# A Fourier-mixing layer and a quantised feed-forward layer: the transform split into even and odd frequencies

## The diff under test

For a frequency f, the table's row e + 512 is the row e times (-1)^f. The weights are therefore folded once: `We` is the sum and `Wo` the difference of their upper and lower halves, even frequencies are made from `We` and odd ones from `Wo`, each with 512 terms in place of 1024. The table has half its rows, with its columns ordered even first. The inverse gives two halves of 512 columns, an even and an odd part; the row is their sum and their difference, which `x2` now forms in three steps. The factor 2/1024 goes into the triangular matrices. GpSimd's pass that scaled x ahead of the residual is gone; its factor and offset (`rp1`, `nmn`, now kept for each x buffer) are applied in `x2`. The carry product of a tile comes one step later, after the next tile's projection for k. The first eight weight jobs move in between the loads of Wq and Wv, with a second buffer for `qn` and `qsd`. In GpSimd's `wq_scale` the job's last step gets a semaphore of its own, `s_qs`.

```diff
@@ -29,16 +29,17 @@
 def host_consts():
     if _CONST_CACHE:
         return _CONST_CACHE
-    e = np.arange(1024, dtype=np.int64)
-    f = np.arange(513, dtype=np.int64)
-    ef = np.outer(e, f)
-    mc = ((256 - ef + 512) % 1024) - 512
-    ms = ((-ef + 512) % 1024) - 512
+
+    e = np.arange(512, dtype=np.int64)
+    f = np.concatenate([np.arange(0, 512, 2), np.arange(1, 512, 2)]).astype(np.int64)
+    fc = np.concatenate([f, [512]])
+    mc = ((256 - np.outer(e, fc) + 512) % 1024) - 512
+    ms = ((-np.outer(e, f[1:]) + 512) % 1024) - 512
     mc[mc == -512] = 0
     ms[ms == -512] = 0
-    MF = np.concatenate([mc, ms[:, 1:512]], axis=1).astype(np.int16)
+    MF = np.concatenate([mc, ms], axis=1).astype(np.int16)
     t = np.arange(128)
-    U = (t[:, None] <= t[None, :]).astype(np.float16)
+    U = ((t[:, None] <= t[None, :]) * (2.0 / 1024.0)).astype(np.float16)
     _CONST_CACHE.update(MF=MF, U=U)
     return _CONST_CACHE
 
...
@@ -102,15 +103,18 @@
 
     with contextlib.ExitStack() as scope1:
         S1 = lambda n, s, d=F32: scope1.enter_context(nc.sbuf_tensor(n, s, d))
-        F16b = S1("f16b", [128, 8 * D], F16)
-        W16a = S1("w16a", [128, 8 * D], F16)
-        wraw = [S1(f"wraw_{i}", [128, D]) for i in range(3)]
+        F16b = S1("f16b", [128, 4 * D], F16)
+        We = [S1("we_0", [128, 4 * D], F16)]
+        Wo = [S1("wo_0", [128, 4 * D], F16)]
+        wf = [S1(f"wf_{i}", [128, 2, D]) for i in range(2)]
+        qnp = S1("qnp", [128, D], F16)
     WgT = SB("wgT", [128, 8 * DFF], F16)
 
     with contextlib.ExitStack() as scopeA:
         SA = lambda n, s, d=F32: scopeA.enter_context(nc.sbuf_tensor(n, s, d))
         G16 = {k: SA(f"g16_{k}", [128, 8 * D], F16) for k in "kqv"}
-        A16 = SA("a16", [128, 8 * D], F16)
+        A16 = SA("a16", [128, 8 * 512], F16)
+        wf.append(SA("wf_2", [128, 2, D]))
         x_sb = [SA(f"x_{i}", [128, D]) for i in range(NXA)]
         xln = [SA(f"xln_{r}", [128, D], F16) for r in range(2)]
         xlnT = [SA(f"xlnT_{r}", [128, 8, 128], F16) for r in range(2)]
@@ -121,7 +125,8 @@
         qT = [SA(f"qT_{i}", [128, 8, 128], F16) for i in range(2)]
         with contextlib.ExitStack() as scopeP:
             SP_ = lambda n, s, d=F32: scopeP.enter_context(nc.sbuf_tensor(n, s, d))
-            W16b = SP_("w16b", [128, 8 * D], F16)
+            We.append(SP_("we_1", [128, 4 * D], F16))
+            Wo.append(SP_("wo_1", [128, 4 * D], F16))
             angb = [SP_(f"angb_{r}", [128, D]) for r in range(2)]
             mfs = [SP_(f"mfs_{r}", [128, D], I16) for r in range(4)]
         fv = [SA(f"fv_{r}", [128, D], F16) for r in range(2)]
...
@@ -381,10 +397,20 @@
 
     def x2(v, t):
         i = t % NXA
+        ev, od = inv_dst(t)[:, 0:512], inv_dst(t)[:, 512:1024]
+        x = x_sb[i]
+        x3 = x[:].rearrange("p (h n) -> p h n", h=2)
         v.wait_ge(s_inv, t + 1)
-        v.wait_ge(s_xa, t + 1)
-        v.scalar_tensor_tensor(x_sb[i][:], inv_dst(t)[:], INV_N2, x_sb[i][:], ALU.mult,
+        v.wait_ge(s_xln, t + 1)
+        v.wait_ge(s_rs, 4 * t + 4)
+        v.scalar_tensor_tensor(x3, x3, rp1[:, i:i + 1],
+                               ev.unsqueeze(1).broadcast_to((128, 2, 512)), ALU.mult,
                                ALU.add).then_inc(s_x2, 1)
+        v.wait_ge(s_x2, 3 * t + 1)
+        v.scalar_tensor_tensor(x[:, 0:512], x[:, 0:512], nmn[:, i:i + 1], od, ALU.add,
+                               ALU.add).then_inc(s_x2, 1)
+        v.scalar_tensor_tensor(x[:, 512:1024], x[:, 512:1024], nmn[:, i:i + 1], od, ALU.add,
+                               ALU.subtract).then_inc(s_x2, 1)
 
     def ffn_vector(v):
         def hmul(t, j):
...
-        for ki, h_w in enumerate((h_wk, h_wq, h_wv)):
-            for ec in range(8):
-                i = ki * 8 + ec
-                if i >= 3:
-                    sp.wait_ge(s_w16, i - 2)
-                sp.dma_start(wraw[i % 3][:], h_w[ec * 128:(ec + 1) * 128, :]).then_inc(s_wraw[i % 3], 16)
-            if ki == 0:
-                xload(0)
-                xload(1)
-                sp.wait_ge(s_sin, 8)
-                for ec in range(8):
+
+
+        def wload(i):
+            ki, c = divmod(i, 4)
+            if i >= 3:
+                sp.wait_ge(s_wo, i - 2)
+            src = (h_wk, h_wq, h_wv)[ki].rearrange("(h e) d -> e h d", h=2)
+            sp.dma_start(wf[i % 3][:], src[c * 128:(c + 1) * 128, :, :]).then_inc(s_wf[i % 3], 16)
+
+        for i in range(4):
+            wload(i)
+        xload(0)
+        xload(1)
+        for j in range(NPRE):
+            wload(4 + j)
+            qload(j)
+            if j == 1:
+                sp.wait_ge(s_sin, 4)
+                for ec in range(4):
                     sp.dma_start_transpose(
                         A16[:].rearrange("p (k n) -> p k n", k=8)[:, :, ec * 128:(ec + 1) * 128],
                         F16b[:, ec * D:(ec + 1) * D]).then_inc(s_aT, 16)
-        qload(0)
-        qload(1)
+            if j >= 2:
+                qtrans(j - 2)
+                qstore(j - 2)
         xlT(0)
         xlT(1)
-        for j in range(NPRE):
+        for j in range(NPRE - 2, NPRE):
             qload(j + 2)
...
-        def stats_xa(t):
+        def ln_scale(t):
             i = t % NXA
             g.wait_ge(s_bn, 3 * t + 3)
             if t >= 1:
                 g.wait_ge(s_xln, t)
-                g.wait_ge(s_xa, t)
             g.tensor_scalar(vtmp[:], mv[:, 1:2], 1e-5, None, ALU.add).then_inc(s_rs, 1)
             g.wait_ge(s_rs, 4 * t + 1)
             g.tensor_tensor(rsn[:], vtmp[:], mhalf[:], ALU.pow).then_inc(s_rs, 1)
             g.wait_ge(s_rs, 4 * t + 2)
-            g.tensor_scalar(nmn[:], mv[:, 0:1], rsn[:], -1.0, ALU.mult,
+            g.tensor_scalar(nmn[:, i:i + 1], mv[:, 0:1], rsn[:], -1.0, ALU.mult,
                             ALU.mult).then_inc(s_rs, 1)
-            g.tensor_scalar(rp1[:], rsn[:], 1.0, None, ALU.add).then_inc(s_rs, 1)
-            g.wait_ge(s_rs, 4 * t + 4)
-            g.wait_ge(s_xln, t + 1)
-            g.tensor_scalar(x_sb[i][:], x_sb[i][:], rp1[:], nmn[:], ALU.mult,
-                            ALU.add).then_inc(s_xa, 1)
+            g.tensor_scalar(rp1[:, i:i + 1], rsn[:], 1.0, None, ALU.add).then_inc(s_rs, 1)
...
         def evac_g(n):
             s.wait_ge(s_gpe, n + 1)
             kn, dc = "kqv"[n // 8], n % 8
-            s.copy(G16[kn][:, dc * D:(dc + 1) * D], PSA[n % 3][:]).then_inc(s_g, 1)
+            s.copy(by_half(G16[kn][:, dc * D:(dc + 1) * D]),
+                   PSA[n % 3][:].rearrange("p (g h f) -> p g h f", g=2, h=2)).then_inc(s_g, 1)
 
         for ec in range(4):
             s.dma_start(mfs[ec][:], h_mf[ec * 128:(ec + 1) * 128, :]).then_inc(s_mf[ec], 16)
         s.wait_ge(s_const, len(ACT_CONSTS) + 1)
-        for ec in range(8):
+        for ec in range(4):
             s.wait_ge(s_ang, 2 * ec + 2)
             s.activation(F16b[:, ec * D:(ec + 1) * D], angb[ec % 2][:], ACT.Sin).then_inc(s_sin, 1)
-            if ec + 4 < 8:
-                s.dma_start(mfs[ec][:], h_mf[(ec + 4) * 128:(ec + 5) * 128, :]).then_inc(s_mf[ec], 16)
         for n in range(24):
             evac_g(n)
+            if n == 7:
+                normx(0)
             if n == 11:
-                normx(0)
-            if n == 15:
                 normx(1)
...
-        def wcast(i):
-            ki, ec = i // 8, i % 8
-            W16 = W16b if ki == 1 else W16a
-            v.wait_ge(s_wraw[i % 3], 16 * (i // 3 + 1))
+        def wfold(i):
+            ki, c = divmod(i, 4)
+            r = ki % 2
+            v.wait_ge(s_wf[i % 3], 16 * (i // 3 + 1))
             if ki == 2:
                 v.wait_ge(s_gpe, 8)
-            v.tensor_copy(W16[:, ec * D:(ec + 1) * D], wraw[i % 3][:]).then_inc(s_w16, 1)
+            v.tensor_tensor(We[r][:, c * D:(c + 1) * D], wf[i % 3][:, 0, :], wf[i % 3][:, 1, :],
+                            ALU.add).then_inc(s_we, 1)
+            v.tensor_tensor(Wo[r][:, c * D:(c + 1) * D], wf[i % 3][:, 0, :], wf[i % 3][:, 1, :],
+                            ALU.subtract).then_inc(s_wo, 1)
 
         v.wait_ge(s_u, 16)
-        v.tensor_scalar(r16[:], u16[:], -1.0, 1.0, ALU.mult, ALU.add).then_inc(s_r16, 1)
-        for ec in range(8):
+        v.tensor_scalar(r16[:], u16[:], -1.0, INV_N2, ALU.mult, ALU.add).then_inc(s_r16, 1)
+        for ec in range(4):
             r = ec % 2
-            v.wait_ge(s_mf[ec % 4], 16 * (ec // 4 + 1))
+            v.wait_ge(s_mf[ec], 16)
             if ec >= 2:
                 v.wait_ge(s_sin, ec - 1)
-            v.tensor_scalar(angb[r][:], mfs[ec % 4][:], PI_HI, None, ALU.mult).then_inc(s_ang, 1)
+            v.tensor_scalar(angb[r][:], mfs[ec][:], PI_HI, None, ALU.mult).then_inc(s_ang, 1)
             v.wait_ge(s_ang, 2 * ec + 1)
-            v.scalar_tensor_tensor(angb[r][:], mfs[ec % 4][:], PI_LO, angb[r][:], ALU.mult,
+            v.scalar_tensor_tensor(angb[r][:], mfs[ec][:], PI_LO, angb[r][:], ALU.mult,
                                    ALU.add).then_inc(s_ang, 1)
```

(141 more changed lines are left out.)

## The computation

```python
def attn(x, Wq, Wk, Wv):                 # x is layer-normalised, D = 1024
    q, k, v = x @ Wq.T, x @ Wk.T, x @ Wv.T
    fk = rfft(k); fk = fk / (abs(fk) + 1e-8)
    fq = rfft(q); fq = fq / (abs(fq) + 1e-8)
    fkv = cumsum(fk * rfft(v), axis=-2)  # along the sequence of 2048
    return x + irfft(fkv * conj(fq), n=D)

x = x + attn(layernorm(x), Wq, Wk, Wv)
# ffn: inputs and weights quantised to FP4 in blocks of 16, DFF = 2816
x = x + ffn(layernorm(x), w_gate, w_up, w_down)
```

## The kernel as it stood

| what | us |
|---|---|
| time, median of 3 runs | 3025.04 (3024.07 to 3026.58) |
| the profiled execution: its own time, and its span | 3005.43, 3003.9 |
| busy in the span: TensorE, VectorE, ScalarE, GpSimd | 2867.4, 2579.3, 990.9, 651.9 |
| chain of waits, share of the span: TensorE, VectorE | 70%, 8% |
| windows, 1200 to 3004 (feed-forward): TensorE busy, VectorE busy | 1789.96, 1589.08 |

### Its profile

How to read it: one execution, slowest core, us unless ns; L and a number is a source line. 1 busy time by engine, 2 the same in 40 slices (tenths; PEclk the granted TensorE clock), 3 DMA queues, 4 the chain that set the end, 5 groups by cost and what they waited for, 6 DMA issues and landing times.

```text
span 3003.9 us, 44152 instructions; the slowest of 8 cores (2992.3 to 3003.9 us)
## 1 busy us (share of the span) xinstructions
PE 2867.4 (95%) x13688; PEld 1339.2 (45%) x13688; DVE 2579.3 (86%) x3778; ACT 990.9 (33%) x1059; POOL 651.9 (22%) x787
## 2 busy tenths in 40 slices
PE   6789999999999996999999999999999999999998
PEld 2334444444444442444444444444444444444443
DVE  4589999999999966888888988888888988898885
ACT  3366666667666661111111111111111111111110
POOL 0255555555455540000000000000000000000000
PEclk9999999999999997999999999999999999999999
DMA  8667766667777755232222232322232232322321
GB/s 248 136 155 176 172 154 158 147 149 172 155 166 170 161 134 177 72 72 76 71 69 78 65 76 71 70 75 72 70 78 70 71 78 63 77 70 71 75 65 44
DMA packets 566057, 325.38 MB, mean 108 GB/s; under 512 B 519104, under 2 KB 519104, under 8 KB 564800
## 3 DMA queue, kind: packets, MB, share of 16 engines
q1 hardware_dynamic: 544944, 241.81, 37.2%
q0 software_dynamic: 19728, 78.65, 6.7%
q10 hardware_dynamic: 1152, 2.10, 0.2%
HBM read 127.96 MB, written 78.64 MB: 69 GB/s over the span
## 4 chain that ended last, share of the span: by engine, by line
PE 70%; DVE 8%; issue 8%; ACT 6%; POOL 5%; DMA 3%; SPq 0%; DVEq 0%; ACTq 0%; POOLq 0%
PE psd L501 20%; PE psa L480 20%; PE psa L483 20%; PE psa L902 7%; PE psa L938 2%; POOL uu L654 2%; ACT uu L728 1%; DVE qbm L221 1%; POOL q L663 1%; DVE w L832 1%; PE psa L891 1%; ACT uu L739 1%; ACT uu L737 1%; ACT uu L735 1%; ACT nn L743 1%
## 5 line engine op out<-in xcount | busy, mean ns | idle before, releaser
L480 PE MATMUL psa<-wgT,xqT 128*128 128x512 f16 (+1 forms) x3072 | 1088.7, 362 | 21.3 <-DVE hf L397 15.1
L483 PE MATMUL psa<-wuT_sb,xqT 128*128 128x512 f16 (+1 forms) x3072 | 1085.3, 362 | 0.0
L344 ACT ACTIVATE sil<-psa 128x512 f32<-128x512 f32 (+1 forms) x384 | 215.5, 562 | 1412.7 <-PE psa L483 1406.7
L501 PE MATMUL psd<-wdT_sb,hqT 128*128 128x512 f16 x2816 | 620.3, 380 | 4.8 <-DMA hqT<-hq 4.8
L480 PEld LDWEIGHTS psa<-wgT,xqT 128*128 128x128 f16 x3072 | 301.2, 98 | 339.6 <-issue 27.0
L483 PEld LDWEIGHTS psa<-wuT_sb,xqT 128*128 128x128 f16 x3072 | 301.2, 98 | 316.2 <-issue 3.6
L501 PEld LDWEIGHTS psd<-wdT_sb,hqT 128*128 128x128 f16 x2816 | 276.0, 98 | 325.5 <-issue 8.1
L311 POOL DMA_DIRECT2D out<-xr x64 | 39.7, 620 | 1236.6 <-DVE xr L418 1216.4
L397 DVE TENSOR_TENSOR hf<-sil,psa 128x512 f32<-128x512 f32 (+1 forms) x384 | 245.2, 638 | 45.9 <-ACT sil L344 45.6
L938 PE MATMUL psa<-a,wT 128*128 128x512 f16 x1008 | 229.5, 381 | 12.6 <-DMA wT<-w 12.6
L229 DVE TENSOR_TENSOR hn<-hf,hiv 128x1024 f16<-128x1024 f32 (+1 forms) x192 | 218.3, 1137 | 20.7 <-DVE hiv L227 0.9
(11 more groups left out here) (86 smaller groups left out, 3149.9 us busy)
## 6 DMA issues: line engine op xcount, KB each, us to landing
x<-x SPq DMA_DIRECT2D x64, 512.0 KB, 5.8
x2spill<-x POOLq DMA_DIRECT2D x64, 512.0 KB, 6.3
xr<-x2spill SPq DMA_DIRECT2D x64, 512.0 KB, 3.4
out<-xr POOLq DMA_DIRECT2D x64, 512.0 KB, 3.0
qraw<-wu SPq DMA_DIRECT2D x22, 512.0 KB, 4.9
qraw<-wg SPq DMA_DIRECT2D x22, 512.0 KB, 5.0
qraw<-wd SPq DMA_DIRECT2D x16, 512.0 KB, 4.9
wuT<-qT SPq DMA_DIRECT2D x22, 256.0 KB, 2.8
```

What stands on the lines that cost most here:

```text
L344: s.activation(sil[n % 3][:, 0:w], PSF(n)[:, 0:w], ACT.Silu).then_inc(s_sil, 1)
L480: pe.matmul(PSF(n)[:, 0:w], xqT[r][:, kk, :], WgT[:, kk * DFF + o: kk * DFF + o + w], start=(kk == 0), stop=(kk == 7))
L483: mm = pe.matmul(PSF(n)[:, 512:512 + w], xqT[r][:, kk, :], WuT[:, 8 * o + kk * w: 8 * o + (kk + 1) * w], start=(kk == 0), stop=(kk == 7))
L501: mm = pe.matmul(PSD[:, hh * 512:(hh + 1) * 512], hqT[r][:, gk, :], WdT[:, gk * D + hh * 512: gk * D + (hh + 1) * 512], start=(gk == 0), s ...
```

## A guess before measuring

VectorE was taken to set the pace of the tiles at least as much as TensorE. Prologue -28, tiles +16 and end -2 sum to -14 us, thus 3011 us, expected between 2972 and 3050.

## On the chip

The kernel now needs 0.77% less time.

The changed kernel took 2999.59 to 3004.50 us against 3024.07 to 3026.58 us, a ratio of 0.9923 (95% interval 0.9900 to 0.9945), so about 23 us less. The profiled executions are closer together: 2999.59 us against 3005.43. A second comparison, on another chip, gave 0.9988 (0.9962 to 1.0014), about 3003 us against 3006. Executions in which the cores of one die ran longer at a lower granted clock are left out of these times and of all that follow. The kernel before ran at 3024 to 3027 us in the first comparison, at 3005.43 us in its own profiled execution and, apart from one run, at 3004 to 3011 us in the later ones. So some 18 of the first 23 us are in no trace, and what they come from stays open. What the traces show, and what the rest of this text explains, is a kernel about 6 us faster.

What follows compares the result with a forecast made beforehand.

Steps and rivals of the forecast that it cites:

- TensorE's saving as slack: Attention tiles: eight fewer matmuls (1.7 us) and the moved carry product (0.7 us) leave TensorE slack, no time saved.
- A tile's price: Attention tiles: each costs about +0.25 us, over 64 tiles +16 us.
- x2: VectorE's residual step: two more half-width steps, about 0.6 us each, with a wait: +1.35 us per tile.
- the last step of z: VectorE, L822: without GpSimd's full-width pass over x, which delays it, 0.4 us come back.
- qn: VectorE product that meets GpSimd's uu sum: freed of the earlier delay, more often goes first, worth about 0.5 us.
- the wait for the norms nn: Attention tiles: 0.2 us of waiting for nn is absorbed.
- The reason for z and qn: VectorE: GpSimd's pass over x delays z, and through that delay qn more often meets the uu sum.
- The prologue: Weight jobs run among the weight loads: VectorE done near 95 us, first k near 123 instead of 152: -28 us.
- The end: The last inverses, at the kernel's end, give 2 us.

Runs made afterwards that it cites:

- the repetition: The changed kernel as it is, run again beside the kernel before on another chip: ratio 0.9988 (0.9962 to 1.0014), about 3003 us against 3006.

## Looking back

### Why the prediction was right in direction, and where its terms were off

The forecast was 3011 us, 14 us less, made of an earlier start (-28 us, read at kq, the first normalised k), slightly dearer tiles (+16 us) and a cheaper end (-2 us). The first comparison gave 23 us less, the two traces 5.8 us less, the repetition a ratio of 0.9988 (0.9962 to 1.0014), in which the direction can't be told. The terms as the traces measure them add up to -5.8 us, less than half of the forecast. None of them explains why the first comparison came out larger than the forecast, so it is in part luck that the forecast time lies near the measured one.

**The main cause of the outcome.** Half the inverse products were taken from an engine that did not pace the tiles, and the sum and difference that replaced them were given to the one that did. VectorE was busy for 275.5 of 300 us before and 277.9 after, and what is left is mostly short waits between its own steps. TensorE lost eight matmuls of about 0.22 us a tile, 1.7 us in 15.4, and got nothing for it. Moving the carry product alone removed TensorE's 27 us of waiting ahead of it in 39 tiles, and the kernel's time was 0.9991 (0.9981 to 1.0001) of the time before. Leaving the two new VectorE steps out of the changed kernel, on the other hand, took 78.5 us off the span (3001.6 to 2923.1 us). What small gain there is comes from the prologue: the first tile reaches the residual 19.1 us earlier, the next 62 take 11.1 us longer, the rest 2.2 us longer.

**TensorE's saving as slack: right.** The forecast said that TensorE's shorter work would become idle time and not a shorter tile. That was the step that set the sign of the tiles' term, and both of those runs bear it out. The clock shows it once more. In the profiled execution of the changed kernel TensorE's granted clock was 0.89 of full in the mean from 300 to 600 us, and 0.81 from 460 to 600 us, which is neither of its two levels (1.2 and 2.4 GHz); what made it fall is not shown. A window of this stretch (busy us and instructions of TensorE, its weight loads, VectorE, ScalarE, GpSimd; then clock, DMA share, GB/s):

```profile
490.00:520.00 30.00, 30.00 (x116) 12.36 (x115) 27.85 (x44) 19.19 (x18) 14.36 (x14) 0.81 0.64 152
```

TensorE was busy without a gap there, VectorE as much as elsewhere, and the tiles came about 15.6 us apart, as they did at a clock of 1.00. In the repetition the clock was 0.98 in both stretches, and 62 tiles took 977.5 us against 975.1. So the slower clock cost nothing.

**A tile's price, +0.25 us forecast, +0.18 measured.** The terms, from the groups of the two traces, per tile: x2 +1.55 us (forecast +1.35), the last step of z -0.40 (forecast -0.4), qn -0.78 (forecast -0.5), the wait for the norms nn -0.25 (forecast -0.2). Two terms were not forecast, and cancel: qsd, a step on 64 block scales, -0.28 (476 to 194 ns) and the sum in w +0.28 (418 to 702 ns). The sum is +0.12 us, or +0.22 with the 0.1 us that the second step of x2 waits for the first. That it came out near the forecast is in part luck: the steps of x2 cost 0.2 us more than forecast and qn gave 0.28 more.

**The reason for z and qn: too narrow.** The forecast said that the pass over x on GpSimd delays VectorE, and that without it the delays go. The means hide that the delays come in some tiles only. Of the 39 tiles from 300 to 900 us, 18 had a long last step of z (1.2 to 1.3 us, the others 0.43) and 16 a long qn (2.8 to 3.4 us, the others 1.23 or, for narrower slices, 0.96); most tiles took about 14.3 or about 17 us. In the changed kernel no z and no qn is long, and nearly every tile takes 15.4 to 15.9 us (durations ns min/median/max; z and qn before, then after):

```profile
L822 DVE TENSOR_TENSOR z<-zx x39: 426/427/1304, 304.6 to 893.2; 128x511 f16<-128x511 f16 x39
L229 DVE TENSOR_TENSOR qn<-qraw,qinv x39: 958/1226/3355, 308.2 to 896.4; 128x1024 f16<-128x1024 f32 x35, 128x768 f16<-128x768 f32 x4
```

```profile
L885 DVE TENSOR_TENSOR z<-zx x39: 426/427/427, 307.7 to 899.7; 128x511 f16<-128x511 f16 x39
L833 DVE TENSOR_TENSOR qn<-qraw,qinv x38: 959/1226/1226, 310.3 to 886.7; 128x1024 f16<-128x1024 f32 x34, 128x768 f16<-128x768 f32 x4
```

So the change put 1.5 us of x2 into every tile, and took away some 2.7 us of meetings in about every second one. In the trace before, the two meetings look like this (timeline, start us, us):

```profile
505.17 1.19 POOL L649 TENSOR_SCALAR x<-x,rp,nmn 128x1024 f32<-128x1024 f32 x1 [1.39 <-ACT xln L691]
...
505.33 1.30 DVE L822 TENSOR_TENSOR z<-zx 128x511 f16<-128x511 f16 x1
...
508.60 2.35 POOL L654 TENSOR_TENSOR uu<-uu 128x1022 f32<-128x1022 f32 x1 [2.24 <-ACT uu L728]
...
508.82 3.22 DVE L229 TENSOR_TENSOR qn<-qraw,qinv 128x1024 f16<-128x1024 f32 x1
```

A step of 0.43 us takes 1.30 and ends 0.27 us behind the pass; one of 1.23 us takes 3.22 and ends 1.09 us behind the uu sum, GpSimd's part of the magnitudes. VectorE's step does most of its work behind GpSimd's end: it waits for it rather than slowing down. The Trainium skill, page "SBUF — State Buffer", section "SBUF: two separate sides", says that VectorE, in a step with two inputs in SBUF, and GpSimd share one pair of ports, held as an exclusive lock for a whole instruction by whichever starts first; these four lines agree. But with the pass put back into the changed kernel, z took 448 ns and qn 1236, so the meetings had ended with the pass in place. What shifts VectorE's products away from GpSimd's work there is most likely the two added steps of x2. With the pass gone and those two steps left out as well, z took 426 ns and qn 1332, so they were not needed either. Moving the carry product alone had not ended the meetings (z 825 ns, qn 1895). The shorter inverse is in both of the other kernels, and was not put in by itself. The size was right; that the pass was the single cause was not.

**The prologue, -28 us forecast, -18 measured.** This is the term that was mis-sized. The forecast had VectorE done near 95 us and the first kq near 123. VectorE's last step of the first eight weight jobs ended at 103 us, as the last weights only landed at 96, and the first kq came at 134. The forecast counted no wait for the loads among which these jobs run. But SyncE's queue issued each load behind a store that waited for a transpose of 8 to 9 us, so that the weight loads came about 10 us apart. That wait is only a part of it. With these stores issued one job later, the first kq came 4.7 us earlier on the slowest cores, but 1.9 us in the mean of all eight, and then VectorE's folding steps, 2.9 us in place of 1.2 where they met a step of GpSimd, were the limit. With the weight jobs back behind the folding, the weights landed at 61 us, the first kq came at 127.3 us (123.3 in place of 130.9 in the mean of eight cores) and the time was 2993 us, the lowest with the whole computation. So the interleaving, on which the forecast rested its gain, takes about 7 us away; what part of the 7 us each wait has stays open.

What gives the earlier start is then the rest, worth some 25 us (first kq at 127.3 in place of 151.9 us). The chain before shows one part of it (start, us, what):

```profile
59.24 24.78 PE psa L891 x114
84.14 0.87 issue
85.00 1.25 ACT xln L691
86.42 1.19 POOL x L649
87.61 1.90 POOL q L663
89.61 1.23 DVE qbm L221
...
94.33 1.94 POOL q L663
```

GpSimd could finish no weight job before its pass over the second tile, which waited for ScalarE, which was emptying the transform product; from then on each job took 6.8 us, because VectorE waited for GpSimd's last step to free the one buffer. The change halves that product, lets ScalarE normalise the first two tiles four products earlier, drops the pass and adds a buffer. Which of the four gives how much was not separated.

**The end, -2 us forecast, +2.2 measured.** From the first step of the last but one x2 on there was no gain from shorter inverses; the last two x2 are each 1.5 us longer on VectorE. The inverse ahead of the last but one did shorten, from 5.3 to 3.6 us on the chain of waits, but the three tiles up to it took 57.5 us against 57.3.

**The size of the first comparison.** That it showed 23 us and the traces 6 is unexplained. It did not come back: beside the kernel before on another chip the ratio was 0.9988.

### What to carry to other kernels

Before halving work on an engine, ask which engine a stage waits for last, and on which engine the halves are put together again: 1.7 us less of TensorE a tile cost 1.5 us more of VectorE, and the stage became longer. Where two engines hold each other up by meeting at one place in a period, any change to the period's length can end or start the meetings, so a gain or loss of that kind should be credited to a cause only after the cause has been put back alone. And work moved in between loads can delay the loads themselves: with the weight jobs among them the last weights landed at 96 us, with the jobs behind them at 61. A queue that issues loads should be read for waits on other transfers that stand in between.

### What the runs showed of the hardware that was not expected

A VectorE step of x2 with a per-partition scalar took longer than the same one with a constant: 1275 against 1214 ns at full width, 747 and 741 against 687 and 679 ns at half width, some 60 ns each. A step with one SBUF operand and a tiny output, qsd (128x64), was held up by GpSimd's pass like the products, 763 against 194 ns, while qbm, the reduction just before it, and the products that read PSUM kept their durations. It works the other way too: GpSimd's steps of one element a partition, such as nmn, averaged 956 ns in the changed kernel against 632 before. In the changed kernel one took 0.98 us beside VectorE's products for z and ended just behind them (at 510.1 us); before, one that fell between two VectorE products took 0.26 us (at 503.3 us).
